# First attention: a group's products in two halves by keys, between the two scores of a sub-step

## What was changed

The eight matmuls of a group, first those of keys 0 to 127 for four heads and then those of keys 128 to 255, are cut in two calls of four. For groups 0 to 3 the first call stands in sub-steps 3, 5 and 7 and in sub-step 1 of the next batch, the second call in the sub-step behind it (4, 6, and 0 and 2 of the next batch). Both stand between the two scores of the sub-step, or, where there are none, at that place. ScalarE's copy of the group stands at the head of the sub-step with the second call, ahead of the exponential. The turns and the normalisations stay where they are.

```diff
--- before.py
+++ after.py
@@ -748,16 +748,17 @@
                                        start=True, stop=True)
                 mm.then_inc(st_ready, 1)
 
-            def attend(b, r, g):
-
-                pe.wait_ge(exp_done, 8 * b + 2 * g + 2)
-                if not (is_first(b) and g == 0):
-                    pe.wait_ge(pv_copied, 4 * b + g)
-                for c in range(KC):
-                    for j in range(4):
-                        mm = pe.matmul(ps[32 * j:32 * j + 32, PV, 0:T], v_b[:, r % RING, c, 4 * g + j, :],
-                                       probs[:, (2 * g + j // 2) % 4, j % 2, c, :], start=(c == 0), stop=(c == KC - 1))
-                mm.then_inc(pv_ready, 1)
+            def attend(b, r, g, c):
+
+                if c == 0:
+                    pe.wait_ge(exp_done, 8 * b + 2 * g + 2)
+                    if not (is_first(b) and g == 0):
+                        pe.wait_ge(pv_copied, 4 * b + g)
+                for j in range(4):
+                    mm = pe.matmul(ps[32 * j:32 * j + 32, PV, 0:T], v_b[:, r % RING, c, 4 * g + j, :],
+                                   probs[:, (2 * g + j // 2) % 4, j % 2, c, :], start=(c == 0), stop=(c == KC - 1))
+                if c == KC - 1:
+                    mm.then_inc(pv_ready, 1)
 
             def turn_y(b, g):
 
@@ -783,6 +784,11 @@
                 for u in range(8):
                     if ahead:
                         score(b + 1, r + 1, 2 * u)
+                    if now and u >= 3:
+                        attend(b, r, (u - 3) // 2, (u - 3) % 2)
+                    if behind and u < 3:
+                        attend(b - 1, r - 1, (u + 5) // 2, (u + 5) % 2)
+                    if ahead:
                         score(b + 1, r + 1, 2 * u + 1)
                     if now and u == 0:
                         turn_max(b, r, 1)
@@ -792,13 +798,9 @@
                         turn_max(b + 1, r + 1, 0)
                     if now:
                         keyed(b, r, u)
-                        if u in (3, 5, 7):
-                            attend(b, r, (u - 3) // 2)
                         if u in (5, 7):
                             turn_y(b, (u - 5) // 2)
                     if behind:
-                        if u == 0:
-                            attend(b - 1, r - 1, 3)
                         if u == 1:
                             turn_y(b - 1, 2)
                         if u == 3:
@@ -806,7 +808,8 @@
 
             pe.wait_ge(rows_set, 2)
             attention_steps(pe, step)
-            attend(B - 1, B - 1, 3)
+            for u in range(3):
+                attend(B - 1, B - 1, (u + 5) // 2, (u + 5) % 2)
             turn_y(B - 1, 2)
             turn_y(B - 1, 3)
 
@@ -1166,6 +1169,10 @@
             def step(b, r):
                 now, ahead, behind = there(b), there(b + 1), there(b - 1)
                 for u in range(8):
+                    if now and u in (4, 6):
+                        copy_group(b, (u - 4) // 2)
+                    if behind and u in (0, 2):
+                        copy_group(b - 1, 2 + u // 2)
                     if now and u == 0:
                         first_part(b, 1)
                     if ahead and u == 2:
@@ -1178,12 +1185,9 @@
                         second_part(b, 1)
                     if ahead and u == 4:
                         second_part(b + 1, 0)
-                    if behind and u == 0:
-                        copy_group(b - 1, 3)
-                    if now and u in (3, 5, 7):
-                        copy_group(b, (u - 3) // 2)
 
             attention_steps(act, step)
+            copy_group(B - 1, 2)
             copy_group(B - 1, 3)
```

## The computation

```python
def _L0_cond_ref(x, mask, Wq, Wk, Wv, b):
    B, C, T = x.shape          # 16, 128, 256
    H = NUM_HEAD               # 16
    Dh = C // H                # 8
    ...
    Q, K, V = (proj(Wq), proj(Wk), proj(Wv))
    att = jnp.einsum('bhqd,bhkd->bhqk', Q, K) * (1.0 / math.sqrt(Dh))
    att = att + b[0]
    m = mask[:, None, None, :]
    att = att * m + (1.0 - m) * NEG_INF
    att = jax.nn.softmax(att, axis=-1)
    y = jnp.einsum('bhqk,bhkd->bhqd', att, V)
    y = y.transpose(0, 2, 1, 3).reshape(B, T, C)
    return y.transpose(0, 2, 1)
```

## The kernel as it stood

| | us |
|---|---|
| median of 3 runs | 1310.85 |
| lowest and highest | 1303.12, 1313.48 |
| the profiled execution | 1298.76 |
| its span in the trace | 1296.9 |
| TensorE matmuls busy | 785.3 |
| VectorE busy | 706.8 |
| ScalarE busy | 461.2 |
| GpSimd busy | 385.9 |

### Its profile

How to read it: one execution, slowest core, us unless ns; L and a number is a source line. 1 busy time by engine, 2 the same in 40 slices (tenths; PEclk the granted TensorE clock), 3 DMA queues, 4 the chain that set the end, 5 groups by cost and what they waited for, 6 DMA issues and landing times.

```text
span 1296.9 us, 20496 instructions
## 1 busy us (share of the span) xinstructions
PE 785.3 (61%) x5174; PEld 509.0 (39%) x5188; DVE 706.8 (54%) x1644; ACT 461.2 (36%) x1004; POOL 385.9 (30%) x394
## 2 busy tenths in 40 slices
PE   2438878888886157774777785023589999860000
PEld 1115444544442023431565564012377777650000
DVE  5266657766643434533556653979556665433433
ACT  2306656655661014442224231000166666540000
POOL 7510000000014401110111111000466766527775
PEclk8758999999998569996899999565699999885555
DMA  3765445444524578861122120000476766874443
GB/s 98 205 89 56 47 51 60 55 46 49 60 65 142 199 167 188 184 167 55 41 77 69 49 81 33 0 0 0 134 190 188 196 193 189 138 125 115 120 119 100
DMA packets 150361, 134.10 MB, mean 103 GB/s; under 512 B 57776, under 2 KB 136144, under 8 KB 149808
## 3 DMA queue, kind: packets, MB, share of 16 engines
q1 hardware_dynamic: 136544, 99.97, 33.5%
q0 software_dynamic: 12240, 33.44, 12.2%
q10 hardware_dynamic: 1536, 0.20, 0.1%
HBM read 92.95 MB, written 40.00 MB: 103 GB/s over the span
## 4 chain that ended last, share of the span: by engine, by line
issue 29%; PE 23%; DMA 14%; POOL 11%; DVE 11%; ACT 5%; SPq 4%; ACTq 1%; DVEq 0%; POOLq 0%
POOL step_region L1849 7%; PE ps L1098 5%; DMA y_rows<-step_region 5%; PE ps L1110 3%; DMA step_region<-step_region 3%; DMA weights_region<-in_x 3%; PE ps L1003 2%; PE ps L1104 2%; SPq L487 1%; ACT step_region L1223 1%; DVE step_region L1646 1%; DVE step_region L1645 1%; POOL weights_region L1755 1%; ACTq L1230 1%; PE ps L985 1%
## 5 line engine op out<-in xcount | busy, mean ns | idle before, releaser
L1827 POOL DMA_INDIRECT step_region<-x_d,step_region x159 | 151.2, 951 | 202.4 <-DVE step_region L1657 138.7
L1354 DVE TENSOR_REDUCE weights_region<-ps 128x2 f32<-128x512 f32 x256 | 163.0, 683 | 57.9 <-PE ps L706 57.3
L1157 ACT ACTIVATE weights_region<-ps 128x1024 f32<-128x1024 f32 x128 | 129.0, 1023 | 37.5 <-PE ps L746 36.1
L706 PE MATMUL ps<-weights_region 96*128 96x256 bf16 x512 | 92.8, 291 | 66.5 <-DMA weights_region<-in_x 51.5
L1098 PE MATMUL ps<-step_region 128*128 128x128 f32 x636 | 107.2, 293 | 26.8 <-ACT step_region L1304 9.1
L1098 PEld LDWEIGHTS ps<-step_region 128*128 128x128 f32 x636 | 91.9, 197 | 62.9 <-DVE step_region L1667 24.8
L1667 DVE COPY step_region<-ps 128x256 f32<-128x256 f32 x159 | 67.5, 424 | 88.8 <-PE ps L1104 86.8
L1849 POOL DMA_INDIRECT step_region<-y_rows,step_region x96 | 93.3, 972 | 41.8 <-issue 28.9
L1755 POOL TENSOR_TENSOR weights_region<-weights_region 8x256 bf16<-8x256 f32 x32 | 20.0, 626 | 286.8 <-ACT weights_region L1143 286.8
L1110 PE MATMUL ps<-weights_region,step_region 128*128 x318 | 101.5, 402 | 0.2 <-DVE step_region L1674 0.2
L1299 ACT ACTIVATE step_region<-weights_region 128x256 f32 x159 | 65.4, 412 | 97.9 <-DVE step_region L1637 75.3
(11 more groups left out here) (215 smaller groups left out, 1468.1 us busy)
## 6 DMA issues: line engine op xcount, KB each, us to landing
y_rows<-step_region SPq DMA_DIRECT2D x159, 128.0 KB
weights_region<-in_w SPq DMA_DIRECT2D x4, 2048.0 KB, 8.6
weights_region<-in_w SPq DMA_DIRECT2D x16, 512.0 KB, 3.8
step_region<-x_d SPq DMA_DIRECT2D x16, 256.0 KB, 3.6
step_region<-in_cond SPq DMA_DIRECT2D x16, 256.0 KB, 4.3
q_parts<-weights_region SPq DMA_DIRECT2D x24, 128.0 KB, 2.5
k_parts<-weights_region SPq DMA_DIRECT2D x24, 128.0 KB, 2.3
weights_region<-q_parts SPq DMA_DIRECT2D x16, 192.0 KB
```

The source lines that it names most:

```text
L706: mm = pe.matmul(ps[:, SCORE + h % 2, c * T:(c + 1) * T], q_op[0:ROW_MAX, slot, h, c * 128:(c + 1) * 128], k_op[0:ROW_MAX, slot, h, :], st ...
L1157: act.activation(probs[:, u % 4, :, :, :].rearrange("p h c t -> p h (c t)"), ps[:, 2 + 2 * (u % 2):4 + 2 * (u % 2), :], ACT.Exp).then_inc( ...
L1354: dve.tensor_reduce(neg_max[:, r % RING, :, h], ps[:, h % 2, :].rearrange("p (c t) -> p c t", c=KC), AX.X, ALU.max, negate=True).then_inc( ...
L1827: pool.indirect_dma_start(x_rows[:, r % AHEAD, :], None, x2_d, bass.IndirectOffsetOnAxis(ap=tile_token[:, r % AHEAD:r % AHEAD + 1], axis=0 ...
```

## Timing with the edit

Slower: a run takes 2.0% more time than it did.

The changed kernel takes 1331.59 us (median of 4 runs, 1322.18 to 1335.57) and the kernel before, in the same runs, 1307.88 us. The ratio is 1.0203, with a 95% interval of 1.0143 to 1.0263: slower by 2.0%, or 24 us between the medians. The interval lies wholly above 1; whether the loss is more or less than 2% it leaves open. The profiled execution took 1330.27 us, and its span is 1328.4 us.

The account below looks back on a forecast made before the run. The prediction took the batch-to-batch loop of maxima and operand loads to bound the first attention. 13 batches x about 0.6 us = 8 us more, less 3 us in the last batch: +5 us on 1310.85, about 1315 us, range 1296 to 1330.

Parts of the forecast that it names:

- What the sub-steps save turns into waiting for the loads: First attention, batch to batch: the loop of loads and maxima closes, so time saved in sub-steps becomes a longer TensorE wait.
- 3 us saved a batch: Inside a batch of the first attention: split products let VectorE work meanwhile, some 3 us less per batch.
- The 3.3 us: Two sub-steps, 4.1 us before, would be set by VectorE's four reductions of 0.64 us and a normalisation of 0.57 us.
- The loop is start, maxima, load issue, landing: First attention: loads are issued 6.7 us after a batch starts, behind its maxima, and land 12.2 us later.
- A half group ahead of the turn costs 0.53 to 0.97 us a batch, about 0.6: Sub-step 0, between the first two scores: added products delay the maxima, 13 batches x about 0.6 us = 8 us more.
- The last batch with scores, with no loads behind it, gives back 3 us: End of the first attention: the last batch with scores has no loads behind it, so it keeps 3 us saved.
- Sum +5 us, range to 1330 us: Whole kernel: 8 us more less 3 us, +5 us on 1310.85, about 1315 us, range 1296 to 1330.
- the chances: Whole kernel: faster by over 1% 0.13, within 1% 0.67, slower by over 1% 0.20.
- strongest other side: Sub-step 0 all at half clock after longer idle time: loop grows 1.4 us a batch, 1329 us; slower by over 1%: 0.20.
- A batch takes 17.3 us: First attention, about 95 to 376 us of the span: a batch in the kernel before takes about 17.3 us.

## Review

### Why the prediction missed

The measured cause: the kernel is 24 us slower because the time between the start of a batch (the first score behind the wait for its loads) and the issue of the loads for the batch after the next grew from 6.25 to 8.12 us. That piece is in a closed loop with the loads' 12.2 us, 13 times over. Two things make it longer, half a group's products in front of the turn of the maxima and TensorE at half clock, and they act together. The length of the piece in single batches of all the runs, the first batch left out, in us:

| | full clock throughout | half clock from the first score on |
|---|---|---|
| without the half group in it | 6.10 | 7.14 |
| with the half group in it | 6.76 | 8.26 |

Taking away either one takes back about 1.4 of the 1.9 us. Putting that half group ahead of the wait for the loads, with the rest of the change kept, brought the piece to 6.67 us and the kernel to 1310.1 us, 4.6 us above the kernel before. Leaving it in its place and keeping TensorE busy through the wait with 30 products of no use brought the piece to 6.75 us and the kernel to 1312.1 us, 8.2 us above the kernel before, of which about 6 us are the filling in the first batch. With the half group moved, five heads of 13 still started at half clock, where nine had; why they became fewer is argued from the shorter waits (2.4 us in place of 4.0) and not tried by itself. In both, the loads' part of the loop was also 0.3 to 0.4 us shorter, for a reason that stays open.

Point by point:

- *What the sub-steps save turns into waiting for the loads.* Right. Two sub-steps went from 4.08 to 3.55 us, and the wait at the head of a batch from 1.84 to 4.05 us. With loads of one head instead of 16, where this wait is gone, the change is worth 32 us (1283.1 to 1251.3 us). The forecast of 3 us saved a batch was too high: 2.0 us was measured, since two sub-steps came out at 3.55 us and not at 3.3. The 3.3 us was VectorE's work alone (its terms, four times 0.64 and 0.57 us, add up to 3.1). With the small loads VectorE was busy for 154 us of 175 in the changed kernel, which is 3.1 us in two sub-steps, but TensorE's matmuls for 174.9 us of 175. That points at TensorE, and not VectorE, as what sets the pace once the products are split; the ends of matmuls are modelled in the trace, and no run tried it.
- *The loop is start, maxima, load issue, landing.* Right, and its landing part stayed at 12.2 us.
- *A half group ahead of the turn costs 0.53 to 0.97 us a batch, about 0.6.* This is the term that was mis-sized. The loop grew by 1.9 us. The 0.6 was a price at full clock, and it about held there: with the wait filled the piece was 0.5 us longer than before in the mean, and with sub-step 0 changed alone its shortest batches took 6.76 us against 6.10. At half clock the half group cost 1.1 us (8.26 against 7.14). But the sum left the clock at the head as it was. In the kernel before, only one batch of 13 was at half clock from its first score on (7.14 us from start to load issue against 6.10). After the change nine were, at 8.25 to 8.27 us. Nor was it summed that half clock prices the whole piece, the turn, the scores and the products behind it, and not only the half group.
- *The last batch with scores, with no loads behind it, gives back 3 us.* It did not. From its first score to the turn of the second half of its maxima it took 16.35 us before (355.37 to 371.72) and 17.18 us after (381.47 to 398.65): it too started at half clock, and lost more at its head than it saved behind.
- *Sum +5 us, range to 1330 us.* Wrong: the median is 1331.6 us, just above the range, and the chances put the most weight on a change within 1%. The prediction did name the missing step as its strongest other side, half clock through all of sub-step 0, with 1.4 us a batch and 1329 us; the measured 1.9 us is above that too. Seen from behind, its own numbers spoke for that side: it had the wait growing by 3 us, in a trace where a wait of 2.2 us was already followed by a group at half clock (1.94 us in place of 1.07).
- *A batch takes 17.3 us.* Over 13 batches it is 18.46 us, from 17.47 to 19.33. It carried nothing in the sum.

So the saving fed the loss. Shorter sub-steps end earlier, TensorE waits longer for the same loads, and after the longer wait it more often starts at half clock, in just the stretch that the loop goes through. With sub-step 0 changed alone, and the other places left as they were, four batches of 13 took 8.26 or 8.27 us and the piece was 7.60 us; with the savings of the other sub-steps nine did, and it was 8.12 us. That is one trace of each. The kernel times, 1.7% and 2.0% above the kernel before, have intervals that overlap, so they do not show this last part of the loss by themselves.

The Trainium skill, "TensorE: Matmul & The Clock Gate", section "Loop structure matters more than you think", sketches a loop in which TensorE idles for a DMA wait each time round, falls to the lower of its two clocks and runs the next matmul cold. This trace agrees in nine batches of 13: behind a wait of 4.51 us, for one, two matmuls of a score took 0.60 us, and 0.39 us when the wait was filled. It was not so in every batch: behind a wait of 4.24 us they took 0.39 us too.

The Trainium skill, "PSUM — Partial Sum Buffer", section "Engine vs sequencer instructions", states that matmuls start and complete in program order. This trace agrees: the turn of the maxima depends on nothing in the half group, yet it starts only behind it, 1.95 us into the batch instead of 0.45.

### What to carry to other kernels

Before work is moved into the idle gaps of a pipeline, find the loop that sets its period and mark the stretch that lies in it: from what the engine is released by to what the next release is issued behind. Put nothing in that stretch, even half a microsecond, when the same work can stand ahead of the wait. And where a saving will only lengthen TensorE's wait, price the stretch behind the wait at half clock as well: here half clock cost 1.0 us in a batch without the moved work in the stretch and 1.5 us with it, against 0.66 us for the moved work at full clock.

### What the runs showed of the hardware

The clock at the head of a batch is not decided by the length of the last wait alone. In the kernel before, a wait of 2.87 us was followed by full clock and one of 2.88 us by half clock (0.61 and 1.03 us for the four matmuls of two scores):

```profile
152.53 0.61 PE L706 MATMUL ps<-weights_region 96*128 96x256 bf16 x4 [2.87 <-DMA weights_region<-in_x]
...
171.43 1.03 PE L706 MATMUL ps<-weights_region 96*128 96x256 bf16 x4 [2.88 <-DMA weights_region<-in_x]
```

The changed kernel started at half clock after a wait of 3.64 us and at full clock after one of 4.24 us (0.61 and 0.39 us for the two matmuls of one score):

```profile
237.40 0.61 PE L706 MATMUL ps<-weights_region 96*128 96x256 bf16 x2 [3.64 <-DMA weights_region<-in_x]
...
320.67 0.39 PE L706 MATMUL ps<-weights_region 96*128 96x256 bf16 x2 [4.24 <-DMA weights_region<-in_x]
```

With the half group ahead of the wait, 1.96 and 3.09 us were followed by full clock and 2.05 us by half. With sub-step 0 changed alone, 1.75 us was enough for half clock from the first score on. Thirty products in the wait, with up to 1.6 us of it left, kept every head at full clock at its first score, though in the batch that followed those 1.6 us the half clock came a little later and the piece from its start to its load issue took 7.04 us instead of 6.77.
